# A written-out table of steps for each engine, and 65 idle transposes, in a fused four-layer graph network

### What does this kernel compute?

```python
h = relu(layernorm(x)); x = x + L0(h)   # one attention head, logits e_src + e_dst
h = relu(layernorm(x)); x = x + L1(h)   # four such heads with elu, a fifth over all four,
                                        # then a feed-forward layer and a layernorm
h = relu(layernorm(x)); x = x + L2(h)   # deg * (x Wi + b) + adj @ (x Wj)
h = relu(layernorm(x)); x = x + L3(h)   # attention with q k v, 8 heads of 32
# attention: softmax(where(adj == 0, -inf, logits)) @ values
```

### Which lines change?

The weights and the choice by rank go away. `PLAN` holds, for every engine, the full list of steps in the order in which that engine runs them, found by moving single steps; `interleave` only merges the five lists. `WARM` places 65 idle transposes instead of 93, at 12 places instead of 20: 39 ahead of steps `aturn:0`, slot 0's `turn:0` and `aturn:2`, which stand first in TensorE's list, and 26 behind. One dependence is added (`ehi:0` after the last `lo5`). The steps themselves are not touched.

```diff
-TOGETHER = 15951677
...
-FAVOUR = (1887789, -2792128, 1418581, 15851177)
-NONE = (0,) * SLOTS
-URGENT = {"x2": (6262246, -908393, 5089567, 512078), "x1": (4925958, -3111572, -4647253, 1360410),
...
-SET_FAVOUR = {"wlo": 6199261, "bvo": 5698541, "cols5": 4720816, "split0": 4694510, "split5": 4513667,
...
+PLAN = {
+    "P": """
+        w.aturn:0 w.spread:0 0.turn:0 w.aturn:2 0.proj:0 w.wt:0 1.turn:0 0.dst:0 w.wdot:0 w.wt:1 2.turn:0
+        1.proj:0 2.proj:0 1.dst:0 w.wdot:1 0.pturn:0 2.dst:0 w.wt:2 0.mix:0 1.pturn:0 w.wdot:2 w.wt:3
+        1.mix:0 w.wdot:3 2.pturn:0 w.wturn:0 0.turn:1 w.spread:5 2.mix:0 0.proj:1 w.wturn:2 0.proj:2
...
+        0.wo:1 1.score:7 3.spturn:5 1.smix:2 2.score:7 1.spturn:6 3.score:7 2.smix:2 2.spturn:6 3.smix:2
+        1.spturn:7 3.spturn:6 2.spturn:7 1.oturn:0 1.smix:3 3.spturn:7 2.smix:3 2.oturn:0 1.wo:0 3.smix:3
+        3.oturn:0 1.wo:1 2.wo:0 3.wo:0 2.wo:1 3.wo:1""",
+    "D": """
+        0.stats:0 w.dots0:0 w.lo0:0 1.stats:0 0.lo:0 2.stats:0 w.adjf:0 w.mask:0 0.sd:0 w.deg:0 1.lo:0
+        0.edge:0 2.lo:0 w.wa:0 0.logit:0 1.sd:0 1.edge:0 2.sd:0 1.logit:0 0.rinv:0 2.edge:0 w.wa:1 0.x0:0
...
+    "A": """
+        w.acols:0 w.split0:0 0.norm:0 0.hi:0 w.acols:2 1.norm:0 0.vals:0 w.wcopy:0 1.hi:0 2.norm:0
+        w.split1:0 2.hi:0 0.leak:0 w.wcopy:1 1.vals:0 0.prob:0 2.vals:0 1.leak:0 0.pvals:0 w.split1:1
...
+    "G": """
+        0.coef:0 1.coef:0 2.coef:0 w.lo1:0 w.lo1:1 w.lo1:2 0.coef:1 1.coef:1 w.lo1:3 3.coef:0 2.coef:1
+        w.lo5:0 w.lo5:1 w.lo5:2 w.lo5:3 0.elo:0 0.elo:1 0.elo:2 1.elo:0 3.coef:1 1.elo:1 2.elo:0 2.elo:1
...
+    "S": """
+        0.put:0 1.put:0 0.put:1 2.put:0 1.put:1 3.put:0 2.put:1 3.put:1""",
+}
...
+        need(s, ("ehi", 0), ("lo5", H1 - 1))
...
+def planned(word):
+
+    s, step = word.split(".")
+    name, arg = step.split(":")
+    return SETUP if s == "w" else int(s), (name, int(arg))
+
+
 def interleave(after):
 
-    follow = {x: [] for x in after}
-    for x in after:
-        for b in after[x]:
-            follow[b].append(x)
-    chain = {}
-    for x in reversed(list(after)):
-        chain[x] = max([delay(x[1], y[1]) + chain[y] for y in follow[x]], default=times(x[1])[0])
+    left = {e: [planned(word) for word in words.split()][::-1] for e, words in PLAN.items()}
     free, began, order = dict.fromkeys("PDAGS", 0), {}, []
-    missing = {x: len(after[x]) for x in after}
-    able = {e: {} for e in "PDAGS"}
     last = dict.fromkeys("PDAGS")
-    late, loud = {}, 0
-
-    def rank(x):
-        s, st = x
-        return chain[x] + (URGENT.get(st[0], NONE)[s] + FAVOUR[s] if s != SETUP else SET_FAVOUR.get(st[0], 0)) + \
-            (TOGETHER if beside(last[STEPS[st[0]][0]], x) else 0), -s
-
-    def enable(x):
-        able[STEPS[x[1][0]][0]][x] = max([began[b] + late[b] + delay(b[1], x[1]) for b in after[x]] + [arrives(x)])
-
-    for x in after:
-        if not missing[x]:
-            enable(x)
-    for _ in after:
-        start, e = min((max(free[e], min(able[e].values())), e) for e in "PDAGS" if able[e])
-        x = max((y for y in able[e] if able[e][y] <= start), key=rank)
-        start = max(able[e][x], free[e] - beside(last[e], x))
-        del able[e][x]
-        last[e] = x
-        busy = times(x[1])[0]
-        late[x] = share(x[1]) * max(0, min(loud - start, busy / (1 - share(x[1]))))
-        if x[1][0] in LOUD or busy > 2000 and e == "G":
-            loud = start + busy
-        free[e] = start + busy + late[x] + ISSUE[e]
-        began[x] = start
+    while any(left.values()):
+        able = []
+        for e in "PDAGS":
+            if left[e] and all(b in began for b in after[left[e][-1]]):
+                x = left[e][-1]
+                ready = max([began[b] + delay(b[1], x[1]) for b in after[x]] + [arrives(x)])
+                able.append((max(ready, free[e] - beside(last[e], x)), e))
+        start, e = min(able)
+        x = left[e].pop()
+        last[e], began[x], free[e] = x, start, start + times(x[1])[0] + ISSUE[e]
         order.append((start, len(order), x))
-        for y in follow[x]:
-            missing[y] -= 1
-            if not missing[y]:
-                enable(y)
-    return [x for _, _, x in sorted(order)]
-
-
-WARM = {(SETUP, "spread", 0): 1, (SETUP, "aturn", 2): 6, (0, "turn", 0): 3, (0, "proj", 0): 15, (2, "dst", 0): 3,
-        (1, "mix", 0): 6, (3, "mix", 3): 6, (3, "eturn", 4): 15, (0, "turn", 4): 4, (3, "up", 0): 4,
-        (2, "msg", 0): 2, (2, "q", 0): 7, (0, "spturn", 1): 5, (3, "turn", 4): 2, (2, "score", 1): 2,
-        (0, "spturn", 3): 4, (2, "spturn", 0): 1, (3, "spturn", 2): 4, (2, "spturn", 5): 1, (1, "spturn", 7): 2}
+    assert set(began) == set(after)
+    return [x for _, _, x in order]
+
+
+WARM = {(SETUP, "aturn", 0): 11, (0, "turn", 0): 12, (SETUP, "aturn", 2): 16, (3, "mix", 0): 1,
+        (1, "nbr", 0): 2, (3, "eturn", 4): 6, (0, "q", 0): 2, (0, "score", 1): 3, (0, "spturn", 0): 1,
+        (0, "spturn", 1): 5, (3, "score", 0): 2, (0, "spturn", 5): 4}
```

More of the change, by code:

```diff
@@ L110 @@
 BESIDE = 0
-TOGETHER = 15951677
 LOUD = ("elo", "gb", "gain", "lo1", "lo5")
 SHARED = {"logit": 0.45, "pnorm": 0.45, "elast": 0.5, "elu": 0.15, "dots5": 0.6}
-FAVOUR = (1887789, -2792128, 1418581, 15851177)
-NONE = (0,) * SLOTS
-URGENT = {"x2": (6262246, -908393, 5089567, 512078), "x1": (4925958, -3111572, -4647253, 1360410),
-          "v": (4627172, 2028686, 3898899, 407428), "oT": (3629269, 574125, -176261, -3025185),
-          "spturn": (3256364, 1118123, -3745023, -3842543),
[3 rows of a table removed]
[L124 to L155, removed]
@@ L156 @@
-SET_FAVOUR = {"wlo": 6199261, "bvo": 5698541, "cols5": 4720816, "split0": 4694510, "split5": 4513667,
[L157 to L161, removed]
+PLAN = {
[3 more added lines that the diff above has]
+        1.mix:0 w.wdot:3 2.pturn:0 w.wturn:0 0.turn:1 w.spread:5 2.mix:0 0.proj:1 w.wturn:2 0.proj:2
+        1.turn:1 0.proj:3 w.wturn:3 0.proj:4 1.proj:1 0.sdp:0 1.proj:2 0.dst:1 2.turn:1 w.wturn:4 1.proj:3
+        0.dst:2 w.wturn:5 1.proj:4 w.wturn:6 1.sdp:0 0.pturn:1 2.proj:1 1.dst:1 w.wturn:7 0.dst:3 w.aturn:1
+        0.mix:1 2.proj:2 w.bvo:0 1.dst:2 0.pturn:2 w.brows:0 1.pturn:1 0.dst:4 w.brows:1 0.mix:2 3.turn:0
+        1.dst:3 2.proj:3 0.pturn:3 3.proj:0 0.mix:3 2.proj:4 3.dst:0 2.sdp:0 0.pturn:4 1.mix:1 2.dst:1
+        0.mix:4 3.pturn:0 2.dst:2 1.pturn:2 3.mix:0 1.dst:4 2.pturn:1 1.mix:2 2.mix:1 2.dst:3 0.proj:5
+        2.pturn:2 3.turn:1 1.pturn:3 0.dst:5 2.mix:2 3.proj:1 2.dst:4 3.proj:2 1.mix:3 3.proj:3 0.pturn:5
+        3.proj:4 2.pturn:3 0.mix:5 3.sdp:0 1.pturn:4 2.mix:3 3.dst:1 0.eturn:4 1.mix:4 3.dst:2 2.pturn:4
+        0.up:0 2.mix:4 3.pturn:1 0.down:0 3.dst:3 1.proj:5 3.mix:1 1.dst:5 2.proj:5 3.pturn:2 1.pturn:5
+        2.dst:5 3.dst:4 3.mix:2 1.mix:5 3.pturn:3 2.pturn:5 3.mix:3 1.eturn:4 2.mix:5 3.pturn:4 1.up:0
+        3.mix:4 2.eturn:4 1.down:0 2.up:0 0.turn:3 3.proj:5 0.msg:0 3.dst:5 1.turn:3 2.down:0 1.msg:0
+        3.pturn:5 0.nbr:0 3.mix:5 1.nbr:0 3.eturn:4 0.turn:4 3.up:0 0.q:0 3.down:0 2.turn:3 0.k:0 1.turn:4
+        2.msg:0 1.q:0 0.v:0 1.k:0 2.nbr:0 0.score:0 3.turn:3 1.v:0 3.msg:0 2.turn:4 0.score:1 2.q:0 3.nbr:0
+        0.spturn:0 2.k:0 0.score:2 2.v:0 1.score:0 0.spturn:1 3.turn:4 1.score:1 0.smix:0 0.score:3 3.q:0
+        0.spturn:2 3.k:0 1.spturn:0 0.score:4 2.score:0 3.v:0 1.score:2 0.spturn:3 2.score:1 1.spturn:1
+        0.smix:1 0.score:5 2.spturn:0 1.smix:0 1.score:3 0.spturn:4 2.score:2 3.score:0 1.spturn:2 0.score:6
+        2.spturn:1 3.score:1 1.score:4 0.spturn:5 3.spturn:0 2.score:3 2.smix:0 1.spturn:3 2.spturn:2
+        3.score:2 0.score:7 0.smix:2 2.score:4 1.smix:1 3.spturn:1 0.spturn:6 1.score:5 3.score:3 2.spturn:3
+        3.smix:0 1.spturn:4 3.spturn:2 2.score:5 0.spturn:7 2.smix:1 3.score:4 0.oturn:0 0.smix:3 2.spturn:4
+        3.spturn:3 1.score:6 0.wo:0 3.score:5 2.score:6 3.smix:1 3.spturn:4 1.spturn:5 2.spturn:5 3.score:6
+        0.wo:1 1.score:7 3.spturn:5 1.smix:2 2.score:7 1.spturn:6 3.score:7 2.smix:2 2.spturn:6 3.smix:2
[4 more added lines that the diff above has]
+        0.edge:0 2.lo:0 w.wa:0 0.logit:0 1.sd:0 1.edge:0 2.sd:0 1.logit:0 0.rinv:0 2.edge:0 w.wa:1 0.x0:0
+        0.stats:1 2.logit:0 1.rinv:0 w.wa:2 3.stats:0 1.x0:0 w.wa:3 1.stats:1 w.cols1:0 2.rinv:0 0.lo:1
+        w.dots5:0 2.x0:0 w.dots5:1 2.stats:1 1.lo:1 w.dots5:2 w.dots5:3 w.cols5:0 0.sd:1 w.wlo:2 0.edge:1
+        w.wlo:3 0.logit:1 w.wlo:4 0.pnorm:1 0.edge:2 2.lo:1 w.wlo:5 1.sd:1 0.logit:2 w.wlo:6 1.edge:1
+        0.edge:3 1.logit:1 0.pnorm:2 0.logit:3 0.elu:0 1.pnorm:1 w.bob:0 1.edge:2 w.bias:0 0.pnorm:3
+        0.edge:4 1.logit:2 0.elu:1 3.lo:0 0.logit:4 1.pnorm:2 1.edge:3 0.pnorm:4 3.sd:0 0.elu:2 3.edge:0
+        2.sd:1 3.logit:0 2.edge:1 1.elu:0 2.logit:1 0.elu:3 2.pnorm:1 2.edge:2 1.logit:3 3.rinv:0 0.elast:3
+        2.logit:2 3.x0:0 3.stats:1 1.edge:4 2.edge:3 2.pnorm:2 2.elu:0 1.pnorm:3 1.elu:1 0.sd:2 2.logit:3
```

(51 more changed lines are left out.)

### What does the profiler show before the change?

How to read it: one execution, slowest core, us unless ns; L and a number is a source line. 1 busy time by engine, 2 the same in 40 slices (tenths; PEclk the granted TensorE clock), 3 DMA queues, 4 the chain that set the end, 5 groups by cost and what they waited for, 6 DMA issues and landing times.

```text
span 267.5 us, 5351 instructions; the slowest of 8 cores (265.1 to 267.5 us)
## 1 busy us (share of the span) xinstructions
PE 245.6 (92%) x1762; PEld 212.1 (79%) x1762; DVE 202.9 (76%) x678; ACT 182.0 (68%) x476; POOL 85.2 (32%) x152
## 2 busy tenths in 40 slices
PE   4889799899989999989998989999898899999996
PEld 3889687687877988879986888878787897777774
DVE  3767889879989977794759554884795869888884
ACT  3377896578969789583477644535455687999960
POOL 2233573002222524150425964288552300000000
PEclk9999999999999999999999999999999999999999
DMA  6995000000000000000000000000377496500003
GB/s 136 299 278 157 1 0 2 1 0 2 0 0 4 1 1 2 0 0 4 0 0 0 2 0 0 4 1 0 84 154 161 97 199 136 120 4 20 23 2 118
DMA packets 10770, 13.48 MB, mean 50 GB/s; under 512 B 1233, under 2 KB 7414, under 8 KB 10742
## 3 DMA queue, kind: packets, MB, share of 16 engines
q1 hardware_dynamic: 10694, 13.12, 20.1%
q10 hardware_dynamic: 48, 0.01, 0.0%
HBM read 5.79 MB, written 1.05 MB: 26 GB/s over the span
## 4 chain that ended last, share of the span: by engine, by line
PE 46%; DVE 21%; ACT 10%; issue 7%; POOL 5%; DVEq 5%; POOLq 2%; DMA 2%; ACTq 0%
PE bankA L1425 9%; PE bankB L1425 7%; PE bankB L1513 6%; DVE LG L1169 3%; PE bankA L1634 3%; PE bankB L1616 3%; DVE LG L1177 3%; PE bankA L1526 3%; DMA HN<-in_L_gnn_a_out 2%; PE bankA L1529 2%; PE bankB L1526 2%; ACT HN L902 2%; PE bankB L1667 2%; POOLq L791 2%; DVE EL L1025 2%
## 5 line engine op out<-in xcount | busy, mean ns | idle before, releaser
L823 POOL TENSOR_TENSOR STACKS<-EL,STACKS 128x256 fp32r<-128x256 f32 x24 | 18.9, 807 | 62.4 <-ACT STACKS L980 62.4
L933 ACT ACTIVATE PLAIN<-LG,NMX 128x256 f32<-128x256 f32 x48 | 23.9, 502 | 5.5 <-DVE NMX L1177 5.3
L902 ACT ACTIVATE HN<-PLAIN,NMR,RS 128x256 f32<-128x256 f32 x32 | 17.5, 595 | 8.4 <-POOL NMR L792 8.2
L1177 DVE CUSTOM_DVE_ANT_0 LG<-LG,LK 128x256 f32<-128x256 f32 x48 | 21.7, 492 | 1.8 <-ACT LK L925 1.3
L959 ACT ACTIVATE PT<-bankB 128x512 f32<-128x512 f32 x32 | 18.9, 590 | 2.3 <-PE bankB L1513 2.3
L1513 PE MATMUL bankB<-ident,PR 128*128 128x128 f32 x128 | 19.0, 277 | 1.4 <-DVE SMX L1314 0.8
L790 POOL TENSOR_TENSOR RS<-VE,minus_half 128x2 f32<-128x2 f32 x20 | 14.7, 736 | 14.0 <-DVE NM L1131 11.4
L925 ACT ACTIVATE LK<-LG 128x512 f32<-128x512 f32 x24 | 15.1, 628 | 3.8 <-DVE LG L1169 3.5
L1513 PEld LDWEIGHTS bankB<-ident,PR 128*128 128x128 f32 x128 | 14.1, 140 | 4.0 <-issue 2.5
L1529 PE MATMUL bankA<-UNDER,PT 128*128 128x256 f32 x64 | 15.6, 387 | 1.4 <-ACT PT L959 1.4
L947 ACT ACTIVATE PR<-LG,SMX 128x256 f32<-128x256 f32 x32 | 15.9, 501 | 1.0 <-DVE SMX L1314 0.5
(11 more groups left out here) (252 smaller groups left out, 806.3 us busy)
## 6 DMA issues: line engine op xcount, KB each, us to landing
STACKS<-PARTS SPq DMA_DIRECT2D x48, 128.0 KB, 2.5
PLAIN<-in_x SPq DMA_DIRECT2D x4, 256.0 KB, 6.2
UNDER<-in_L_gnn_W_heads SPq DMA_DIRECT2D x4, 256.0 KB, 8.1
UNDER<-in_L_gnn_W_out SPq DMA_DIRECT2D x1, 1024.0 KB, 12.4
out_dram<-UNDER SPq DMA_DIRECT2D x8, 128.0 KB, 1.8
UNDER<-in_L_gnn_W SPq DMA_DIRECT2D x1, 512.0 KB, 9.8
UNDER<-in_L_gnn_W SPq DMA_DIRECT2D x1, 256.0 KB, 4.3
LK<-in_adj SPq DMA_DIRECT2D x1, 256.0 KB, 7.0
```

Source lines behind the costliest of these rows:

```text
L823: ins = pool.tensor_tensor(EQ[s][:, c * H1 + e, :], EL[s][:, c, :], ER[s][:, e * K + c, :].bitcast(f32), ALU.subtract)
L902: ins = act.activation(HN[s][:, t, :], src[s][:, t, :], f, bias=NMR[s][:, t:t + 1], scale=RS[s][:, t:t + 1])
L933: ins = act.activation(PR[s][:, t, :], LG[s][:, t, :], ACT.Exp, bias=NMX[s][:, t:t + 1], scale=-1.0, accum_out=SUM[g % 2][s][:, t:t + 1])
L1177: ins = dve.tensor_tensor_reduce(out=LG[s][:, t, :], in0=LG[s][:, t, :], in1=LK[s][:, t, :], scale=-SLOPE[g], scalar=3.0e38, op0=ALU.add, ...
```

### What were the times without the change?

| of the profiled execution, slowest core | |
|---|---|
| its own time | 269.29 us |
| span of that core | 267.5 us (the 8 cores: 265.1 to 267.5) |
| TensorE matmul busy (PE) | 245.6 us, 92% |
| VectorE busy (DVE) | 202.9 us, 76% |
| ScalarE busy (ACT) | 182.0 us, 68% |
| GpSimd busy (POOL) | 85.2 us, 32% |
| granted TensorE clock | 1.0 in all cores and slices |
| chain that ended last | PE 46%, DVE 21%, ACT 10%, issue 7%, POOL 5%, DVEq 5% |

### What was expected?

TensorE was taken to bound most of the kernel, busy 245.6 of 267.5 us. From 268.3 us, 1.4 and 1.1 us for idle transposes and 1.8 us for order came off, giving 264.0 us, range 259.0 to 269.0 us.

### What happened to the run time?

The kernel now needs 0.63% less time.

The changed kernel takes 0.9937 times the time of the kernel before (95% interval 0.9914 to 0.996; medians 267.5 and 268.9 us of 20 runs each): 0.6% faster, where 264.0 us, 1.6% less, was forecast. The time lies inside the stated range of 259.0 to 269.0 us. The medians are of all executions and the ratio is of those not counted as slow; of the five left out for the changed kernel, three (268.9 to 269.3 us) show no slowed die but are the upper end of its spread, and with them the ratio of the medians is 0.996.

A forecast was written before the change was run, and what follows sets the result against it.

The forecast's parts named there:

- The idle transposes, forecast as 2.5 us saved: Behind the front, fewer idle transposes on TensorE: 1.4 us less from 200 us on, 1.1 us less between 20 and 200 us.
- The price of 0.11 us each: Cost of one idle transpose where TensorE is the limit, from four on the chain that took 0.44 us.
- the front: Idle transposes there go from 25 to 39; the 14 fall where TensorE waits for data anyway, counted as nothing.
- The order, forecast as 1.8 us: A better step order wins a tenth of TensorE's 18.1 us of idle time outside its first wait.
- The clock, named as the way to the other side: With 42 fewer idle transposes TensorE might fall to 1.2 GHz, 8 us longer, 272 us; slower by over 0.5% had 0.16.

### Why the gain was smaller than forecast

**Main cause.** The new order makes two stalls of TensorE that the kernel before did not have, and behind them TensorE's clock falls to 1.2 GHz (a dip): near 46 us on every core, near 230 us on some. They take back most of what the change saves. With 32 idle transposes put into the first stall, every real step in its place, neither dip occurs and the kernel takes 0.9781 of the time before; the changed kernel takes 0.9937. The difference is 4.2 us, about as much as the whole gain that was forecast (4.3 us). It is not all half clock: in that run the late wait, too, came in pieces of at most 1.4 us instead of one of up to 2.4 us. That the time still lay inside the stated range is luck in part: a saving and a loss, neither of them in the sum at its size, nearly cancelled.

**The idle transposes, forecast as 2.5 us saved.** The price of 0.11 us each was right (32 of them took 3.65 us). The step that failed is to take those that go away as pure saving. In the old order the 65 new places made the kernel slower, ratio 1.0045. At 28 us the gap that six of them had filled stood empty; on four of the eight cores the clock fell there, and the next eight matmuls took 3.52 us on the core read, against 1.99 us in the kernel before. The other four cores gained only some 0.3 us in the mean, since TensorE waited in place of the idle work: 4.4 us for the low halves of activations, against 2.6 to 2.8 us before. In the new order the 65 places are better than 91 of the old ones by 0.5%, 1.4 us. Part of that comes from the front, where the first product of slot 0 started 1.9 us earlier on the core read; the forecast had put nothing there.

**The order, forecast as 1.8 us.** This term was mis-sized. With the clock held up in the first stall the kernel is 0.0219 x 268.9 = 5.9 us faster than the one before, although it then runs 97 idle transposes, four more than before. No run parts this from the new places of the idle transposes with the clock up. If these are worth the 1.4 us that they gave with the first dip in, 4.5 us is left for the order, two and a half times the forecast; that is an estimate.

**The clock, named as the way to the other side.** The forecast tied a fall of the clock to the idle transposes that go away, priced it at 8 us at half clock, and left it out of the sum. It did fall, but in the new order for another reason: with 91 of the old idle transposes put back at their old steps the first dip is still there. What makes it is the place of a step. VectorE's last `dots5`, a multiply and sum over tiles of 128x256, now runs beside GpSimd's `lo5`, the subtraction that makes the low half of a weight. Its four pieces take 1.3 to 1.4 us instead of 0.42, the step behind them that TensorE needs (`0.sd:1`) comes late, and TensorE stands for 3.8 us. Holding `lo5` back until `dots5` is done takes that wait to 0.8 us, leaves the clock at 1.00 there, and takes the kernel to 0.9782. The Trainium skill, page "SBUF — State Buffer", section "Who interferes with whom", has the rule: a VectorE instruction with two inputs in SBUF contends with a GpSimd instruction that reads SBUF. By that rule the trace agrees: `dots5` multiplies two SBUF tiles, and each of its pieces lasted about as long as one `lo5` (1.36 us at the median).

The stand itself cost more than the half clock behind it. Cores without any dip ended at 259.3 us in the mean with `lo5` held back, and at 261.5 us with the stall left and filled by idle transposes; with the first dip as well, at 262.0 us. So the stand was worth about 2.2 us to a core and this dip about 0.5 us, both estimates from the spans of single executions.

**The slowest core, not foreseen at all.** A second stall came from the order of the puts, the transfers that move q and k into place: VectorE's copy and then TensorE wait for slot 2's second put, which the table moved to seventh place of eight. The wait was 0.7 to 2.4 us long, and its length does not settle whether a dip follows: two cores stood for 2.4 us, one had the dip and ended at 264.8 us, the other had none and ended at 263.4 us. The kernel's time is the slowest of eight: the cores without the late dip ended at 261.1 to 263.4 us, the slowest one with it at 265.6 us. With only the put order of the kernel before restored the ratio is 0.9877, 1.6 us better. With idle transposes in that stall, at the cost of 3.3 us of added work, the dip is gone on all cores but the ratio, 0.9905, is not clear of the changed kernel's. In the run with 32 idle transposes in the first stall the late dip was absent too; why was not tried and stays open.

### What carries over to other kernels?

A table of steps must be read for what runs side by side on VectorE and GpSimd, and for where it leaves TensorE standing: filling one stall of 3.8 us with idle work was worth 4.2 us here, as much as the reordering and the idle work together had been forecast to bring. Look at the granted clock in short stretches on every core before counting idle work as waste, and ask whether an engine that is spared idle work will only wait; idle transposes pay in the gaps that are really there, and a change of order moves those gaps. On eight cores, compare the spans of all of them: a stall that is marginal on one core decides the time on another.

### What did the runs show of the hardware?

- The same first stall, 3.8 us on the cores read, was followed by stretches of half clock of different lengths: on core 3 from about 44.8 to 51.6 us, on core 1 from about 46.9 to 50.3 us.
- Late in the changed kernel stands of 1.6, 2.0, 2.2 and 2.4 us (cores 5, 6, 3 and 0) were followed by half clock, and stands of 0.7, 0.8, 1.9 and 2.4 us (cores 1, 7, 2 and 4) were not. The Trainium skill, page "TensorE: Matmul & The Clock Gate", section "Why this matters for your kernels", advises against idle gaps between bursts of matmuls because the clock then goes back to half; the trace of the first stall agrees, with 0.50 behind it on all eight cores. The page's advice is for longer gaps than the late ones, and for those the measurement decides.
- Next to GpSimd instructions of 1.36 us (median) the same VectorE instruction took 1.31 to 1.40 us instead of 0.42, about one for each of GpSimd's; a far smaller subtraction of two tiles (128x16) took 1.02 us instead of 0.18.
